# GpSimd copies the scans' last columns, and u's silu runs in two bursts

## The diff under test

u's silu of a half is done in two bursts of four blocks each (slots -43 and -20) where it was one (slot -22); the halo is added in two parts in front of them, and x_proj's blocks wait for the burst that they read. x_proj moves from slots -20 and -19 to -18 and -17, its eviction from -16 to -15; one input projection, one burst of the gates' silu (45 to 37) and one turned gate move too. The last columns are no longer copied by ScalarE, two states at a time (128x2, 256 copies); GpSimd copies four at a time (128x4, 128 copies) immediately ahead of its product with C and waits for its own copy. VectorE waits for the copy in odd halves.

```diff
@@ -43,12 +43,12 @@
 
 
 
-IN_SLOT = [-79, -74] + [GQ * j - 85 for j in range(2, E)]
+IN_SLOT = [-78, -73, -68] + [GQ * j - 85 for j in range(3, E)]
 XIN_AT = CONV_AT = 3
 
 IN_FIRST = [-63, -59, -54, -50, -46, -42, -37, -29]
-HALO_SLOT, SILU_SLOT = [-24], [-22]
-XP_SLOT, LOW_SLOT = [-20, -20, -19, -19], [-16]
+HALO_SLOT, SILU_SLOT = [-45, -24], [-43, -20]
+XP_SLOT, LOW_SLOT = [-18, -18, -17, -17], [-15]
 DTP_SLOT = [GQ * e - 9 for e in range(E)]
 SP_SLOT = [GQ * e - 7 for e in range(E)]
 DTU_SLOT = [GQ * e - 5 for e in range(E)]
@@ -62,8 +62,8 @@
 CM_SLOT = [2 * i + 2 for i in range(NP)]
 SUM_SLOT = [g - g % 2 + 4 for g in range(NG)]
 DIAG_SLOT = [GQ * e + 1 for e in range(E)]
-SZ_SLOT = [5, 13, 29, 45]
-SZT_SLOT = [GQ * e + 9 for e in range(5)] + [43, 48, 65]
+SZ_SLOT = [5, 13, 29, 37]
+SZT_SLOT = [GQ * e + 9 for e in range(5)] + [43, 49, 65]
 SZC_SLOT = [s + 1 for s in SZT_SLOT]
 Y_SLOT = [GQ * e + 11 for e in range(E)]
 X2_SLOT = [s + 1 for s in Y_SLOT]
@@ -561,8 +561,8 @@
 
             def xproj(h, part, gates):
                 wait(pe, s_szs, gates)
-                if part == 0:
-                    wait(pe, s_u, n(h, 1, 0))
+                if part % 2 == 0:
+                    wait(pe, s_u, n(h - 1, 2, part // 2 + 1))
                 for e in range(part * 2, part * 2 + 2):
                     mm = pe.matmul(pA[0:2 * R, :], xp[:, e, :], u[h % 2][:, e, :], start=(e == 0), stop=(e == E - 1))
                 if part == 3:
@@ -750,11 +750,11 @@
                 nc.scalar.activation(u[h % 2][:, j, :], bank[:], ACT.Identity, bias=cb[:, j:j + 1],
                                      scale=cw[:, j, HALO:HALO + 1]).then_inc(s_xin, 1)
 
-            def silu_u(h):
-                wait(act, s_cv, n(h, HALO * E, HALO * E))
+            def silu_u(h, part):
+                wait(act, s_cv, n(h, HALO * E, HALO * E // 2 * (part + 1)))
                 if h % HB:
-                    wait(act, s_hal, (h // HB + 1) * HALO)
-                uu = u[h % 2][:].rearrange("p e t -> p (e t)")
+                    wait(act, s_hal, (h // HB * 2 + part + 1) * HALO)
+                uu = u[h % 2][:, part * (E // 2):(part + 1) * (E // 2), :].rearrange("p e t -> p (e t)")
                 nc.scalar.activation(uu, uu, ACT.Silu).then_inc(s_u, 1)
 
             def low(h, bank=pA):
@@ -775,11 +775,6 @@
 
                 wait(act, s_bmd, n_made(DVE_GROUPS, h, QG * e - 1))
                 nc.scalar.copy(pU[:], dtu[e % 2][:]).then_inc(s_dcp, 1)
-
-            def keep_carry(h, g):
-                e, q = divmod(g, QG)
-                wait(act, s_scan, n(h, NU, QN * (g + 1)))
-                nc.scalar.copy(carry[:, e, q * QN:(q + 1) * QN], states[g % NST][:, :, T - 1]).then_inc(s_carry, 1)
 
             def decays(h, g):
                 e = g // GQ
@@ -787,12 +782,6 @@
                     wait(act, s_sp, n(h, E, e + 1))
                 for i in range(GN):
                     k = g * GN + i
-                    if k % QN == 1:
-
-                        if k >= 2 * QN and h % HB == 0:
-                            keep_carry(h, k // QN - 2)
-                        elif k < 2 * QN and h % HB == 1:
-                            keep_carry(h - 1, NG - 2 + k // QN)
 
                     wait(act, s_scan, n(h, NU, k - NDB + 1))
                     nc.scalar.activation(pDec[bank_of(h, k)][:], dt[e % 2], ACT.Exp, scale=an[:, k:k + 1]).then_inc(s_dec, 1)
@@ -933,8 +922,8 @@
                     gates = at(SZ_SLOT, g, h)
                     for e, k in steps_due:
                         softplus(k, e)
-                    for _, k in silus:
-                        silu_u(k)
+                    for part, k in silus:
+                        silu_u(k, part)
                     for part, k in gates:
                         gate_silu(k, part)
                     if steps_due or silus or gates:
@@ -1001,6 +990,8 @@
                         wait(dve, s_bmp, n_made(POOL_GROUPS, h, g))
                     else:
                         wait(dve, s_bmd, n_made(DVE_GROUPS, h, g))
+                if h % HB and k % QW == 0:
+                    dve.wait_ge(s_carry, h // HB * NP + k // QW + 1)
                 wait(dve, s_dec, n(h, NU, k + 1))
                 st = states[g % NST][:, i, :]
                 nc.vector.tensor_tensor_scan(st, pDec[bank_of(h, k)][:], st,
@@ -1245,25 +1236,27 @@
                 e, q = divmod(i, NQ)
                 if e == 0:
                     wait(pool, s_cq[q], n(h, 16, 16))
+                wait(pool, s_scan, n(h, NU, QW * (i + 1)))
+                st = pairs[i % (NST // 2)][:]
                 if h % HB == 0:
-                    wait(pool, s_carry, h // HB * NG + 2 * (i + 1))
-                else:
-                    wait(pool, s_scan, n(h, NU, QW * (i + 1)))
-                st = pairs[i % (NST // 2)][:]
+                    nc.gpsimd.tensor_copy(carry[:, e, q * QW:(q + 1) * QW], st[:, :, T - 1]).then_inc(s_carry, 1)
+                    pool.wait_ge(s_carry, h // HB * NP + i + 1)
                 nc.gpsimd.tensor_tensor(st, st, cbc[:, QW * q:QW * (q + 1), :], ALU.mult).then_inc(s_hc, 1)
 
-            def add_halo(h):
-
-                wait(pool, s_cv, n(h, HALO * E, HALO * E))
+            def add_halo(h, part):
+
+                blocks = slice(part * (E // 2), (part + 1) * (E // 2))
+                done = (h // HB * 2 + part) * HALO
+                wait(pool, s_cv, n(h, HALO * E, HALO * E // 2 * (part + 1)))
                 for i in range(HALO):
-                    tap = cw[:, :, i:i + 1].broadcast_to([P, E, HALO - i])
-                    nc.gpsimd.tensor_tensor(halw[i][:], halo[:, :, i:HALO], tap, ALU.mult).then_inc(s_hw, 1)
+                    tap = cw[:, blocks, i:i + 1].broadcast_to([P, E // 2, HALO - i])
+                    nc.gpsimd.tensor_tensor(halw[i][:, blocks, :], halo[:, blocks, i:HALO], tap, ALU.mult).then_inc(s_hw, 1)
                 for i in range(HALO):
-                    pool.wait_ge(s_hw, h // HB * HALO + (i + 1))
+                    pool.wait_ge(s_hw, done + i + 1)
                     if i:
-                        pool.wait_ge(s_hal, h // HB * HALO + i)
-                    dst = u[h % 2][:, :, 0:HALO - i]
-                    nc.gpsimd.tensor_tensor(dst, dst, halw[i][:], ALU.add).then_inc(s_hal, 1)
+                        pool.wait_ge(s_hal, done + i)
+                    dst = u[h % 2][:, blocks, 0:HALO - i]
+                    nc.gpsimd.tensor_tensor(dst, dst, halw[i][:, blocks, :], ALU.add).then_inc(s_hal, 1)
 
             def rstd2(h, t):
                 wait(pool, s_bn, n(h, 3 * TT, 3 * t + 3))
@@ -1287,9 +1280,9 @@
                         step_times_u(k, e)
                     if h == 0 and g == 8:
                         ln1_rstd(slice(1, B), 2)
-                    for _, k in at(HALO_SLOT, g, h):
+                    for part, k in at(HALO_SLOT, g, h):
                         if k % HB:
-                            add_halo(k)
+                            add_halo(k, part)
 
             pool.wait_ge(s_c, 6)
             def ln1_rstd(rows, k):
```

## The program it belongs to

```python
x = einsum('bld,ed->bel', ctx, in_proj_w)             # 512 -> 1024 channels
u = silu(causal_conv4(x) + conv_b)
dt_low, Bm, Cm = split(einsum('bdl,ed->bel', u, x_proj_w))
dt = softplus(einsum('brl,dr->bdl', dt_low, dt_proj_w) + dt_proj_b)
# per token t, channel d and state n (16 of them):
state = state * exp(dt * A) + (dt * u) * Bm
y = sum_n(state * Cm)
x = x + tanh(g) * (y + D * u) * silu(layernorm(x))
# then: router softmax, top 256 tokens per expert, one shared 1024x1024 product, added to x
```

## The kernel as it stood

| | |
|---|---|
| median of 3 runs | 2208.98 us (2205.53 to 2209.02) |
| profiled execution: time, span | 2204.61 us, 2202.8 us |
| busy share: VectorE (DVE) | 88% |
| GpSimd (POOL) | 78% |
| TensorE (PE) | 75% |
| ScalarE (ACT) | 64% |
| chain that ended last: POOL, PE, DVE, ACT | 23%, 22%, 22%, 12% |

### Its profile

One profiled execution on the slowest core, in us unless ns is written; L12 is line 12 of the kernel. 1 busy time (PEld: TensorE's weight loads), 2 busy tenths in 40 slices (PEclk: granted clock), 3 DMA queues, 4 the chain that ended last, 5 costly groups with the idle time before them and its releaser, 6 DMA issues.

```text
span 2202.8 us, 23532 instructions
## 1 busy us (share of the span) xinstructions
PE 1654.2 (75%) x7564; PEld 1079.4 (49%) x7564; DVE 1935.2 (88%) x2082; ACT 1414.0 (64%) x2358; POOL 1711.0 (78%) x606
## 2 busy tenths in 40 slices
PE   7356666668888888888888888798887777799710
PEld 2235445555555555555554555455554555554300
DVE  7989899999999899979997999889988999930696
ACT  3456767776778777776887677867787777622000
POOL 0578899988899899988998999798989999930000
PEclk8677888889899999999899999898999898899865
DMA  9600232043735383436434553537442733376078
GB/s 366 237 25 14 80 132 104 30 144 112 278 124 174 98 296 125 166 108 239 159 116 158 198 212 116 168 126 263 130 142 86 287 128 131 96 252 229 0 314 352
DMA packets 144475, 358.69 MB, mean 163 GB/s; under 512 B 15842, under 2 KB 18402, under 8 KB 135138
## 3 DMA queue, kind: packets, MB, share of 16 engines
q1 hardware_dynamic: 140610, 343.57, 44.3%
q10 hardware_dynamic: 3744, 13.63, 1.5%
HBM read 310.48 MB, written 46.66 MB: 162 GB/s over the span
## 4 chain that ended last, share of the span: by engine, by line
POOL 23%; PE 22%; DVE 22%; issue 15%; ACT 12%; DMA 3%; ACTq 1%; DVEq 0%; POOLq 0%; SPq 0%
POOL states L1253 14%; DVE states L1006 13%; POOL states L1241 7%; PE pM L651 6%; PE pY L590 6%; ACT pDec L798 4%; PE pA L558 3%; DVE states L993 2%; DVE u L983 2%; PE pA L567 2%; ACT L771 1%; PE pD L632 1%; ACT L941 1%; PE pY L586 1%; POOL dtu L1232 1%
## 5 line engine op out<-in xcount | busy, mean ns | idle before, releaser
L1253 POOL TENSOR_TENSOR states<-states,cbc 128x2048 f32<-128x2048 f32 x256 | 1159.2, 4536 | 112.7 <-ACT carry L782 82.6
L798 ACT ACTIVATE pDec<-steps,an 128x512 f32<-128x512 f32 x1024 | 693.3, 688 | 408.6 <-DVE states L1006 406.3
L590 PE MATMUL pY<-con,states 128*128 128x128 f32 x4096 | 594.7, 308 | 195.1 <-POOL states L1253 195.0
L590 PEld LDWEIGHTS pY<-con,states 128*128 128x128 f32 x4096 | 549.6, 161 | 314.8 <-POOL states L1253 260.4
L1006 DVE TENSOR_TENSOR_SCAN states<-pDec,carry,states 128x512 f32<-128x512 f32 x512 | 628.0, 1271 | 47.2 <-ACT pDec L798 46.5
L1006 DVE TENSOR_TENSOR_SCAN states<-pDec,states 128x512 f32<-128x512 f32 x512 | 597.3, 1209 | 60.1 <-ACT pDec L798 59.7
L1241 POOL TENSOR_TENSOR states<-dtu,bbc 128x1024 f32<-128x1024 f32 x192 | 454.6, 2368 | 69.6 <-PE pY L590 56.5
L651 PE MATMUL pM<-wk,xfT 128*128 128x512 f32 x896 | 459.0, 628 | 3.2 <-ACT stg L865 2.7
L993 DVE TENSOR_TENSOR states<-pU,bbc 128x1024 f32<-128x1024 f32 x320 | 386.7, 1208 | 7.2 <-DMA bbc<-bc_scratch 4.4
L558 PE MATMUL pA<-ctx_sb,win 128*128 128x512 f32 x448 | 218.1, 632 | 46.4 <-issue 21.4
L651 PEld LDWEIGHTS pM<-wk,xfT 128*128 128x128 f32 x896 | 160.1, 204 | 105.7 <-issue 92.9
(11 more groups left out here) (175 smaller groups left out, 1402.5 us busy)
## 6 DMA issues: line engine op xcount, KB each, us to landing
wk<-in_expert_w SPq DMA_DIRECT2D x448, 256.0 KB, 4.1
bbc<-bc_scratch SPq DMA_DIRECT2D x32, 1024.0 KB, 6.9
cbc<-bc_scratch SPq DMA_DIRECT2D x32, 1024.0 KB, 8.9
sz<-in_x SPq DMA_DIRECT2D x34, 512.0 KB, 5.8
xt<-in_x SPq DMA_DIRECT2D x15, 1024.0 KB, 5.9
win<-in_winT SPq DMA_DIRECT2D x58, 256.0 KB, 2.6
x_scratch<-xt SPq DMA_DIRECT2D x14, 1024.0 KB, 6.6
xr<-x_scratch SPq DMA_DIRECT2D x28, 512.0 KB, 4.3
```

Of the source, the lines that this page charges most:

```text
L590: mm = pe.matmul(pY[:, eT(t)], states[g % NST][:, i, eT(t)], ident, start=False, stop=(q == QG - 1 and i == QN - 1 and t == TT - 1), is_tr ...
L798: nc.scalar.activation(pDec[bank_of(h, k)][:], dt[e % 2], ACT.Exp, scale=an[:, k:k + 1]).then_inc(s_dec, 1)
L1253: nc.gpsimd.tensor_tensor(st, st, cbc[:, QW * q:QW * (q + 1), :], ALU.mult).then_inc(s_hc, 1)
```

## Forecast, written ahead of the run

VectorE was taken to lead, with GpSimd close behind. Savings of 21 us (u's silu) and some 14 us (carry copies), 35 in all, less 15 for a full GpSimd, gave 2189 us, between 2170 and 2210.

## Timing with the edit

Run time went down by 1.6%.

The changed kernel took 2171.32 us (2167.19 to 2173.36, 4 runs) against 2207.26 us before (the three runs above and one more): ratio 0.9836, 95% interval 0.9816 to 0.9856, 36 us less. The time lies in the range, near its lower end.

A forecast was written before the change was run, and what follows sets the result against it.

The forecast's parts named there:

- where time is lost: Between start and tail: VectorE leads, GpSimd close behind; VectorE mostly waits for decays, 11.1 and 13.9 us in two halves.
- the size of the burst: u's silu on ScalarE: two 4.4 us bursts instead of 6.2 save about 3 us, seven times, 21 us.
- the place: u's silu on ScalarE: the two bursts would stand away from a softplus; the old one came soon after one.
- the gates' burst costs next to nothing: ScalarE's 4.1 us burst of the gates' silu, following u's silu, was read as costing the scans next to nothing.
- ScalarE's copies as the reason why even halves wait 3 us longer for decays: Carry copies leaving ScalarE would remove 3 us of decay waits in four even halves, with overlap deducted some 14 us.
- the 15 us given back by a full GpSimd: GpSimd, nearly full in even halves, would set the pace in stretches: 15 of the 35 us saved are lost.
- The price of a copy: GpSimd, even half: 32 copies and six more halo operations at 0.3 us each, 11 us, to some 225 of 228.

## Review

### Why the forecast was right in its time, and wrong in most of its reasons

The main cause of the 36 us is the new order of the work around the scans: ScalarE's burst for u's silu, moved two slots later together with x_proj, and the last burst of the gates' silu, moved away from behind it. It is not the length of the burst and not the copies. With u's silu in one burst, in the new order and with GpSimd's copies, the kernel took 2162.4 us; with two bursts in the old order, and nothing else changed, 2204.2 us, where before is 2208.8. From before to after, one step at a time:

| step added | time, us | difference |
|---|---|---|
| before (beside most of these runs) | 2208.8 | |
| last columns copied by GpSimd | 2201.1 | -7.7 |
| u's silu two slots later, with x_proj, its eviction, three input projections and a turned gate | 2177.3 | -23.9 |
| last burst of the gates' silu from slot 45 to 37 | 2162.4 | -14.9 |
| u's silu in two bursts (the change) | 2171.3 | +8.9 |

The times of the second step and of the change were taken in other sessions, in which before was 2207.3 us; each taken against its own before, the last three steps are -22.3, -16.4 and +10.5 us. The steps are not independent: the gates' move alone, with u's silu in its old place, cost 7.4 us.

- **Right: where time is lost.** The forecast read that VectorE leads and loses its time waiting for decays, the most at u's silu, and put 1 to 1.5 us of wait on each of the two bursts. In an odd half that wait shrank from 5.1 us to 0.84 us behind the first burst and 0.21 us behind the second, and VectorE's busy time stayed.
- **Wrong: the size of the burst, the term that carried the sum.** Dividing it was to save 3 us a half, 21 us. In the old order the halved bursts saved 4.6 us in all. In the new order they cost 8.9 us: a burst here carries two table loads of 1.28 us, whatever its length, and dividing it adds another pair in each of seven halves. In half 3 the second burst saves the scans 1.17 us (0.21 instead of 1.38), the first costs 0.84, and the next idle time, behind a softplus, is 1.96 us where the undivided burst left 0.78: the half is 0.9 us longer. What makes that last wait longer is not settled.
- The Trainium skill, "ScalarE: Activation LUTs", section "What ACT_TABLE_LOAD costs", gives about 1283 ns for a table load whatever the set; the 1283 ns of every load in these traces agree. Of the drain of about 1380 ns that the section adds to each switch, the trace of before shows none: a load that ran from 943.34 us for 1.28 us had its silu behind it at 944.64.
- **Missed: the place.** The forecast saw in the new place only that it is away from a softplus. Two scans were ahead of the burst in both places. In the new one VectorE has four pieces of other work beside it (3.75 us) that need no decay, and the scans' idle time in an odd half falls from 5.08 to 1.38 us with the burst undivided. In an even half it falls less, from 6.40 to 4.18 us.
- **Missed: what stands behind the burst.** ScalarE's read of the logits came after the burst; TensorE idled 6.33 us for it, the expert product came late, ScalarE stood 6.07 us at its eviction with decays behind it, and the scans lost 3.99 us a second time. In the new order the read is ahead of the burst, the product is done before x_proj, and this chain is gone. No run moved the read or x_proj alone, so which of the two ended it is not shown. The wait was there in the trace of before, under TensorE and ScalarE, and the forecast looked at VectorE's and GpSimd's waits alone.
- The Trainium skill, "PSUM — Partial Sum Buffer", section "Engine vs sequencer instructions", says that ScalarE's queue is strictly first in, first out. The trace agrees: the read of the logits ran at 952.79 us, behind the burst, while TensorE stood waiting for it.
- **Wrong: the gates' burst costs next to nothing.** That was read from the old order. With u's silu in its new place and the gates still right behind it, the scans idled 3.02 us more at the gates in half 3, and the kernel took 14.9 us more than with the gates moved away.
- **Wrong: ScalarE's copies as the reason why even halves wait 3 us longer for decays.** With the copies alone moved, the wait in half 4 fell only from 15.0 to 13.8 us, and after the whole change even halves still wait some 4 us longer than odd ones, mostly because ScalarE waits for a turned gate ahead of u's silu. The copies were worth 7.7 us in the old order; in the new one, putting them back took the kernel to 2175.5 us, 4 us more, within the uncertainty. GpSimd's idling for them, 17.0 us in that half, had almost all been slack.
- **Wrong: the 15 us given back by a full GpSimd.** The price of a copy was about right: 0.19 us, and some 0.28 us until the product behind it began, where the forecast had 0.3; the halo's additions took 0.21. GpSimd's busy time in an even half rose from 207 to 213 us before to 216 to 219 us, not to 225. But the even halves did not get longer for it: moving the copies alone saved time, and with one burst half 4 shrank to 224.9 us.

That the time fell into the range, near its lower end, is in part luck. A gain put on the wrong parts and a loss that did not come partly cancelled.

Not settled: which of the pieces moved together with u's silu (x_proj, its eviction, three input projections, one turned gate) has which share of the 23.9 us. They were not run apart.

### What to carry to other kernels

A burst on an engine that feeds the critical one is priced by what the critical engine can do meanwhile without it, and by what stands behind the burst in its own program that third engines wait for; both are read from a timeline of all engines around it. Move the burst before dividing it: each part pays the table loads again. And the idle time that a wait shows on a second engine is worth only what the half gets shorter when it is gone.

### What was not expected of the hardware

An undivided silu of 128x4096 (3.62 us and two loads, 6.2 us of ScalarE) can stand almost hidden (1.38 us of idle scans) in an odd half in which VectorE is busy for 97% of the time (223.2 of 229.1 us). GpSimd's strided copy of 128x4 took 191 ns, about as long as ScalarE's of 128x2 (179 ns), and GpSimd was busy for 218 of 224.9 us in half 4 of that kernel, a half that was still 6.2 us shorter than before.
